# Local attention layers: how the mask reaches the scores' PSUM bank

**Trace summary.** The page is one execution under the profiler, slowest core; times in us unless marked ns, Lnnn a source line. Parts: engine busy times, 40 slices in busy tenths (PEclk is TensorE's granted clock), DMA queues, the critical chain, the costliest instruction groups (busy, mean ns, idle before and its releaser), DMA issues. The chain is left out here.

```text
span 4771.7 us, 118293 instructions
## 1 busy us (share of the span) xinstructions
PE 4446.4 (93%) x45408; PEld 3473.7 (73%) x45408; DVE 3624.8 (76%) x6437; ACT 3026.3 (63%) x4718; POOL 1787.2 (37%) x966
## 2 busy tenths in 40 slices
PE   6999589999999999999999999999999999689999
PEld 2333278887788877888778887888878888468878
DVE  6888578888788888888878888788888878466553
ACT  5777367676667766776667676766766776233333
POOL 0000155554555545555445554555545555000000
PEclk9999799999999999999999999999999999889999
DMA  0000122222222222222222222222222222100000
GB/s 28 5 5 5 47 62 57 59 56 50 81 58 52 60 65 64 56 60 56 68 61 59 53 59 70 64 53 59 60 70 57 58 60 54 59 7 5 9 7 5
DMA packets 132797, 229.65 MB, mean 48 GB/s; under 512 B 29080, under 2 KB 33824, under 8 KB 131104
## 3 DMA queue, kind: packets, MB, share of 16 engines
q1 hardware_dynamic: 132256, 222.28, 17.9%
HBM read 29.23 MB, written 4.19 MB: 7 GB/s over the span
## 5 line engine op out<-in xcount | busy, mean ns | idle before, releaser
L660 POOL TENSOR_TENSOR qk_rotated<-qk_rotated,rotary_sines 128x1024 f32<-128x1024 f32 x384 | 922.9, 2403 | 1693.3 <-DVE rotary_sines L748 1693.3
L671 POOL TENSOR_TENSOR qk_rotated<-qk_rotated,rnorm 128x1024 f32<-128x1024 f32 x384 | 732.8, 1909 | 7.4
L756 DVE TENSOR_REDUCE qk_sumsq<-qk_squared 128x16 f32<-128x1024 f32 x384 | 467.5, 1218 | 297.6 <-ACT qk_squared L502 297.6
L221 PE MATMUL ps_proj<-qkv_w_hi,x_shifted_hi 128*128 128x512 f32 x1152 | 495.2, 430 | 36.5 <-DVE qkv_w_lo L716 24.0
L509 ACT ACTIVATE q_t<-ps_qk_t 128x512 f32<-128x512 f32 x384 | 229.4, 597 | 464.2 <-PE ps_qk_t L277 464.2
L738 DVE TENSOR_TENSOR qk_rotated<-ps_proj,rotary_scaled 128x1024 f32<-128x1024 f32 x384 | 467.9, 1219 | 7.6 <-ACT qk_squared L502 4.3
L748 DVE TENSOR_TENSOR rotary_sines<-ps_proj,rotary_scaled 128x1024 f32<-128x1024 f32 x384 | 467.0, 1216 | 1.6 <-POOL qk_rotated L660 1.6
L523 ACT ACTIVATE k_t_by_head<-ps_qk_t 64x512 f32<-64x512 f32 x768 | 452.0, 588 | 11.9 <-PE ps_qk_t L286 2.4
L223 PE MATMUL ps_proj<-qkv_w_hi,x_shifted_lo 128*128 128x512 f32 x1152 | 459.1, 399 | 0.0
L222 PE MATMUL ps_proj<-qkv_w_lo,x_shifted_hi 128*128 128x512 f32 x1152 | 458.1, 398 | 0.0
L502 ACT ACTIVATE qk_squared<-ps_proj 128x1024 f32<-128x1024 f32 x384 | 392.2, 1021 | 68.4 <-DVE qk_sumsq L756 50.1
(11 more groups left out here) (248 smaller groups left out, 9723.5 us busy)
## 6 DMA issues: line engine op xcount, KB each, us to landing
v_by_window<-v_tokens SPq DMA_DIRECT2D x1152, 128.0 KB, 2.4
v_by_window<-v_tokens SPq DMA_DIRECT2D x384, 64.0 KB, 2.1
v_by_window<-v_by_window SPq DMA_DIRECT2D x192, 64.0 KB, 2.0
qkv_w_raw<-in_layer_qk_dram SPq DMA_DIRECT2D x7, 1664.0 KB, 7.9
layer_w<-in_layer_w_dram SPq DMA_DIRECT2D x6, 580.5 KB, 3.9
layer_w<-in_layer_w_dram SPq DMA_DIRECT2D x6, 512.0 KB, 3.6
f_x<-in_x_dram SPq DMA_DIRECT2D x8, 256.0 KB, 5.7
x_attn<-f_y SPq DMA_DIRECT2D x8, 256.0 KB, 2.0
```

Of the source, the lines that this page charges most:

```text
L221: mm(out, hi, HI[:, o:o + 512], start=True, stop=False)
L660: tt(u, u, TB[:], ALU.add).then_inc(added, 1)
L671: tt(u, u, r.unsqueeze(3).broadcast_to((P, 2, 8, DH)), ALU.mult).then_inc(scaled, 1)
L756: nc.vector.reduce_sum(SS[:, 16 * i:16 * i + 16], SQ[:].rearrange("p (h e) -> p h e", e=DH), AX).then_inc(sumsq, 1)
```

**Starting point.**

| what | value |
|---|---|
| median of 3 runs | 4777.37 us |
| profiled execution, its own time | 4773.44 us |
| span of its profile | 4771.7 us |
| mean granted TensorE clock | 0.964 |
| TensorE (PE) busy | 4446.4 us, 93% |
| VectorE (DVE) busy | 3624.8 us, 76% |
| ScalarE (ACT) busy | 3026.3 us, 63% |
| GpSimd (POOL) busy | 1787.2 us, 37% |

**Computes.**

```python
q = l2norm(q) * qs
k = l2norm(k) * ksc
q = q * cos * scale + rotate_half(q) * sin * scale
k = k * cos * inv + rotate_half(k) * sin * inv
...
mask = (it < jb) | (it > jb + w) | (jb == -1)
sim = jnp.einsum('bhwie,bhwje->bhwij', bq, bk2) * QK_SCALE
sim = jnp.where(mask, -jnp.finfo(sim.dtype).max, sim)
attn = jax.nn.softmax(sim, -1)
out = jnp.einsum('bhwij,bhwje->bhwie', attn, bv2)
```

**Change tried.** ScalarE copies the mask from SBUF into the scores' bank, once for each group, right behind the copies of that slot's transposed keys. The score products accumulate onto what the copy left. The identity product of the mask goes. The mask is loaded straight into a float32 tile, with one VectorE conversion fewer at the start, and one product into the bank ahead of the first turn seeds it. TensorE waits for the copy (`masked`); ScalarE waits for the exponential of the group before, on its own list.

```diff
-        MASKR = sb("mask", [P, 2, P], F32R)
+        MASK = sb("mask", [P, 2, P])
...
-            sp.dma_start(TB[:, 0:2 * P], consts["mask"]).then_inc(const_in, 16)
+            sp.dma_start(MASK[:].rearrange("p a b -> p (a b)"), consts["mask"]).then_inc(const_in, 16)
...
                 base = TILE0 - WIN if g.t == 0 else HALO
-                after(pe, exped, g.n)
-                mm(S[:].rearrange("p (c k) -> p c k", k=P), IDR[:], MASKR[:, g.t:g.t + 1, :].broadcast_to([P, 4, P]), start=True, stop=False,
-                   skip_group_check=True)
+                pe.wait_ge(masked, g.n + 1)
                 pe.wait_ge(qt_out, g.n + 1)
                 pe.wait_ge(kt_out, g.n * 2 + 2)
...
             pe.wait_ge(split, 6)
+            mm(S[:].rearrange("p (c k) -> p c k", k=P), IDR[:], IDR[:].unsqueeze(1).broadcast_to([P, 4, P]), start=True, stop=True,
+               skip_group_check=True).then_inc(seeded, 1)
             turns(pe, first, turn)
...
+            def mask_in(g):
+
+                if g.live:
+                    if isinstance(g.n, int) and g.n == 0:
+                        act.wait_ge(seeded, 1)
+                    after(act, exped, g.n)
+                    a(S[:].rearrange("p (c k) -> p c k", k=P), MASK[:, g.t:g.t + 1, :].broadcast_to([P, 4, P]), ACT.Copy).then_inc(masked, 1)
...
                 k_t_out(gt[0])
+                mask_in(gt[0])
                 probs_t_out(gs[0])
                 square(n1, 1)
...
                 k_t_out(gt[1])
+                mask_in(gt[1])
                 centered_sq(e)
                 square(n1, 2)
                 probs_t_out(gs[1])
...
                 k_t_out(gt[2])
+                mask_in(gt[2])
                 halo_copy(now, 0)
                 probs_t_out(gs[2])
                 square(n1, 3)
...
                 k_t_out(gt[3])
+                mask_in(gt[3])
                 probs_t_out(gs[3])
                 square(n2, 0)
```

More of the change, by code:

```diff
@@ L122, in layers_phase @@
         scaled, tq_mm, tk_mm, qt_out, kt_out, halo = (sem(x) for x in ("qk_scaled", "tq_mm", "tk_mm", "qt_out", "kt_out", "halo"))
+        seeded, masked = sem("seeded"), sem("masked")
         scores, nmax, shifted, exped, esum, rsum = (sem(x) for x in ("scores", "nmax", "shifted", "exped", "esum", "rsum"))
@@ L131, in layers_phase @@
         CH = 11
-        NSETUP = 12
+        NSETUP = 11
         QK_PIECES = ((0, 0, 0), (0, 1, 1), (1, 0, 0), (1, 1, 1))
@@ L696, in _ @@
             dve.wait_ge(const_in, 48)
-            cp(MASKR[:].rearrange("p a b -> p (a b)"), TB[:, 0:2 * P]).then_inc(setup, 1)
             cp(IDR[:], IDENT[:]).then_inc(setup, 1)
@@ L702, in _ @@
             nc.vector.memset(TINY[:], 1e-24).then_inc(setup, 1)
-            dve.wait_ge(setup, 8)
+            dve.wait_ge(setup, 7)
             for i in range(2):
```

**After the run.** The kernel now needs 0.89% more time.

| | before | with the change |
|---|---|---|
| median | 4777.51 us (4777.08 to 4781.41, 4 runs) | 4817.05 us (4813.99 to 4821.98, 4 runs) |
| ratio to before | 1 | 1.0089 (95% interval 1.0076 to 1.0102) |
| span of the profile | 4771.7 us | 4820.2 us |
| turn within a layer, median | 35.69 us | 36.27 us |

The change makes the kernel slower by 0.9%, about 40 us. A line of part 1 of the page after shows the work that moved: TensorE (PE) is listed as busy for 34 us less than before, ScalarE (ACT) for 188.6 us more.

A forecast was written before the change was run, and what follows sets the result against it. The prediction took TensorE, together with the row maximum's chain through VectorE and ScalarE, to set the pace; 1.2 - 0.4 - 0.2 = 0.6 us a turn over 96 turns added 58 us, giving 4835 us, range 4740 to 4885.

The forecast's parts named there:

- That the pace isn't TensorE's alone: Layers phase: TensorE is nearly always busy, but its shift product also needs VectorE's row maximum, in a chain through ScalarE.
- what TensorE saves in the other quarters is lost waiting for the row maximum: Quarters of a turn other than the first: TensorE's time saved by removing mask products brings nothing; no separate size given.
- The term for ScalarE's copies: Second and third quarter: two 0.60 us mask copies in ScalarE's back-to-back stretch delay the shift product by up to 1.2 us.
- The term for the first quarter: First quarter of a turn: removing the mask's identity product from TensorE wins back about 0.4 us.
- The absorbed term: Where ScalarE waits for the gate's product, that wait takes in some of the copies' delay, 0.2 us a turn.
- The sum: Whole turn: copies' delay less the first quarter's gain and the absorbed part, 1.2 - 0.4 - 0.2 = 0.6 us longer.
- The step from turns to the whole: Whole kernel: 0.6 us a turn over 96 turns adds 58 us, so 4835 us.
- The rival: ScalarE takes copies in its gaps, scores start earlier every quarter, about half of 155 us comes through: 4700 us; faster: 0.24.

**Why the forecast of a small loss held, and where its terms were off.**

The main cause of the 0.9% loss: the mask copies of the second and third quarter of a turn lengthen a stretch in which ScalarE works back to back. It ends in the square, VectorE's sum of squares waits for the square, the row maximum stands behind that in VectorE's fixed order, and TensorE's shift product waits for the maximum. The fourth quarter grew from 9.21 to 10.11 us. The other three together shrank by 0.31 us, and the turn went from 35.69 to 36.27 us. With mask copies in those two quarters alone the kernel took 4832.6 us, with copies in the other two alone 4759.8 us, against 4776.3 us for the kernel before in the same set of runs. With all four copies, but VectorE taking the row maximum ahead of the sum of squares, it took 4759.0 us, while the same swap without the copies gave 4766.6 us, against 4772.0 us before in that set.

**That the pace isn't TensorE's alone** held. Leaving the mask out altogether saved 40 us, where full pay for 384 products had been put at 115 to 155 us.

**The step "what TensorE saves in the other quarters is lost waiting for the row maximum"** held for the second quarter: with the mask left out the wait at its shift grew from 0.63 to 0.86 us, and the interval stayed at 8.85 us. It missed in the third. There the missing product was worth 0.34 us by itself (8.53 to 8.19 us), and with the copies only 0.08 us came through (8.45 us). The rest went into TensorE's direct waits for late ScalarE work. Over the whole trace the weight loads of the product with the values idled 18.7 us for the copy of the transposed probabilities, against 1.4 us before, and those of the variance product, behind the square of the centred values, 9.9 us against 1.1 us: some 0.3 us a turn. A third such wait, of the key transposes for the query copy, stands ahead of the fourth quarter's shift; with the row maximum taken first it stays, and the turn is 0.20 us longer than with no mask at all.

**The term for ScalarE's copies**, "up to 1.2 us" from two copies of 0.60 us, was too large. A mask copy of the second quarter is listed at 583 ns, but it moved the operation behind it by only 0.49 us, and the two copies together moved theirs by 0.97 us. The copy began 0.10 us before the listed end of the key copies ahead of it (2009.44 against 2009.54). The Trainium skill, page "Perfetto Trace Analysis", section "Optimizing Scalar/DVE Operations", states that the part of a ScalarE instruction's profiled time in which its write is acknowledged overlaps with the next one. The trace agrees for the key copies and the mask copy behind them, by that 0.10 us, but not for the mask copy and the step behind it, whose starts lie 0.60 us apart (2009.44 and 2010.04).

**The term for the first quarter**, "about 0.4 us is won back", was too large by nearly half. The first quarter's interval fell from 9.10 to 8.87 us, 0.23 us, with the change and without any mask alike. Before, the score products began 0.54 us after the product ahead of the mask's in that quarter, 0.51 us of it behind the start of the mask's product; after, they began 0.31 us behind the same product (medians). So most of the distance behind the mask's product didn't belong to it and stayed when it went. The trace calls the idle time of the weight loads there "issue", a wait that it gives no reason for. Over the whole trace it was 102.5 us against 124.9 us before.

**The absorbed term**, 0.2 us that ScalarE would have waited for the gate's product anyway, was 0.17 us.

**The sum** was 1.2 - 0.4 - 0.2 = 0.6 us a turn. With measured terms it is 0.97 - 0.23 - 0.17 = 0.57 us, and the turn itself grew by 0.58 us. That 0.6 came so close is in part luck: the two errors cancelled.

**The step from turns to the whole** was also off. Multiplying by 96 gave 58 us, but the time grew by only 40. 96 times the measured 0.58 us is 56 us. The turns next to a layer's boundary behave otherwise: what all turns take above the median turn fell from 63.6 us to 52.9 us in the profiled executions (worked out from the starts of the shift products), 11 us less. It is 46 to 53 us in the three traced kernels whose fourth quarter had grown by over 0.7 us, and 61 to 68 us in the five others, which fits a loss that in part doesn't show at the boundaries. What makes those turns gain wasn't tried. The other 5 us of the 16 can't be placed: these two profiled executions lie 48.5 us apart, 9 us more than the medians.

**The rival**, that ScalarE, busy about two thirds of the time, takes the copies in its gaps, holds for the first and fourth quarter: copies there alone gained 0.4%. Of the whole change it is false, since the gaps aren't in the middle of the turn.

**What to carry to other kernels.**

Before giving a spare engine more work, find the stretches in which it works back to back and what waits for the end of each; a mean share of 63% says nothing about them. The same copy was a gain in two places and a loss in two others, and where it was a loss, swapping two steps of a third engine took the loss away and left a gain of 7.5 us over the kernel without the copies and with the same swap. Price an operation in a packed queue by how far it moves the start of the next one, not by its listed time.

**What the runs showed of the hardware.**

A ScalarE copy of 128x512 float32 from SBUF took 583 ns into PSUM (the mask copy, median) and 632 ns into SBUF (a copy of the same mask into a spare tile). The Trainium skill, page "ScalarE: Activation LUTs", section "Step-by-step: what each stage is for", states that ScalarE writes PSUM faster than SBUF, and these two rows agree.

A mask product was listed at 507 ns in the mean, and taking it from TensorE shortened the first quarter, which had no wait at its shift, by 0.23 us, less than half.

Less than a copy's listed time counted in the packed queue. The mask copy moved the step behind it by 0.49 us and the spare copy by 0.54 us, where 583 and 632 ns were listed.
